# ScalarE's order inside a turn of the joint move and sum stage: lane one-hots first, copies of gathered rows second

**Profile.** The page is one execution under the profiler, slowest core; times in us unless marked ns, Lnnn a source line. Parts: engine busy times, 40 slices in busy tenths (PEclk is TensorE's granted clock), DMA queues, the critical chain, the costliest instruction groups (busy, mean ns, idle before and its releaser), DMA issues. The chain is left out here.

```text
span 10464.9 us, 252582 instructions
## 1 busy us (share of the span) xinstructions
PE 7337.2 (70%) x65650; PEld 6063.6 (58%) x65651; DVE 5917.6 (57%) x20529; ACT 3955.1 (38%) x13004; POOL 6244.1 (60%) x6304
## 2 busy tenths in 40 slices
PE   5999433355555555555555659999999999999996
PEld 4888411133333333333333548888888888888885
DVE  5888633366666666666666774444444444444444
ACT  4888321155555555555555941111111111111111
POOL 0000077777666666666665017777777777777773
PEclk9999755555555555555555555555555555555556
DMA  5940132254444444444443343333333333333332
GB/s 229 378 169 0 33 81 77 73 123 112 111 111 112 109 109 111 111 110 108 108 109 98 102 113 87 86 86 87 86 87 86 86 86 87 86 86 86 86 86 57
DMA packets 706637, 1085.09 MB, mean 104 GB/s; under 512 B 212289, under 2 KB 448148, under 8 KB 706295
## 3 DMA queue, kind: packets, MB, share of 16 engines
q1 hardware_dynamic: 506548, 774.81, 27.1%
q0 software_dynamic: 200000, 309.20, 11.1%
HBM read 757.38 MB, written 325.98 MB: 104 GB/s over the span
## 5 line engine op out<-in xcount | busy, mean ns | idle before, releaser
L999 POOL DMA_INDIRECT moved<-tables,place x3125 | 3116.7, 997 | 2432.0 <-issue 2009.8
L1367 POOL DMA_INDIRECT tables<-a_half,src_i x3125 | 3078.7, 985 | 1491.3 <-issue 951.7
L961 PE MATMUL ps_moved<-tables,lane_hot 128*128 128x64 bf16 x11250 | 1024.8, 239 | 1382.9 <-ACT lane_hot L988 972.9
L961 PEld LDWEIGHTS ps_moved<-tables,lane_hot 128*128 128x128 bf16 x11250 | 867.1, 126 | 1697.5 <-issue 1406.4
L1468 ACT ACTIVATE src_cols<-src_cols 128x640 f32<-128x640 f32 x625 | 460.5, 737 | 3513.7 <-DVE src_cols L1392 3513.7
L973 ACT ACTIVATE tables<-ps_rows,edge_cols 128x64 f32<-128x64 f32 x3125 | 709.7, 319 | 2405.5 <-PE ps_rows L944 1790.0
L1392 DVE TENSOR_TENSOR src_cols<-ps_pre,tables 128x640 f32<-128x640 f32 x625 | 515.2, 824 | 1823.5 <-DMA tables<-a_half,src_i 1823.5
L932 PE MATMUL ps_rows<-tables,dst_hot 128*128 x10830 | 742.1, 241 | 1099.7 <-DVE dst_hot L861 1088.7
L1487 PE MATMUL ps_msum<-tables,src_cols 128*128 128x64 f32 x6250 | 1498.2, 426 | 0.0
L1487 PEld LDWEIGHTS ps_msum<-tables,src_cols 128*128 128x128 f32 x6250 | 1380.7, 329 | 136.8 <-issue 136.8
L932 PEld LDWEIGHTS ps_rows<-tables,dst_hot 128*128 128x128 bf16 x10830 | 644.5, 128 | 1201.8 <-issue 1183.9
(11 more groups left out here) (224 smaller groups left out, 9665.5 us busy)
## 6 DMA issues: line engine op xcount, KB each, us to landing
tables<-in_dst SPq DMA_DIRECT2D x625, 320.0 KB
tables<-moved SPq DMA_DIRECT2D x1125, 162.5 KB
moved<-sums SPq DMA_DIRECT2D x281, 650.0 KB, 5.9
m_dst_rows<-in_dst SPq DMA_DIRECT2D x625, 160.0 KB
moved<-tables,place POOLq DMA_INDIRECT x3125
tables<-a_half,src_i POOLq DMA_INDIRECT x3125
b_rows<-b_half SPq DMA_DIRECT2D x625, 48.0 KB
base_rows<-tile_bases SPq DMA_DIRECT2D x625, 2.9 KB
```

The source lines that it names most:

```text
L961: last = pe.matmul(sum_at(t), hot[:, s, j, :], piece, start=(i == j == 0), stop=(i == 2 and j == G - 1))
L999: pool.indirect_dma_start(out=moved[:, :], out_offset=bass.IndirectOffsetOnAxis(ap=place[:, k, j:j + 1], axis=0), in_=rows[:, k, j, :], in ...
L1367: pool.indirect_dma_start(out=a_rows[:, s, j, :], out_offset=None, in_=a_dram[:, :], in_offset=bass.IndirectOffsetOnAxis(ap=src_i[:, s, j: ...
```

**Old kernel.**

| | us |
|---|---|
| median of 3 runs | 10469.5 (10469.41 to 10473.64) |
| the profiled execution: its own time | 10466.71 |
| the profiled execution: span from the first to the last instruction | 10464.9 |

**Reference program.**

```python
# layer 0, with row = src, col = dst, self loops added
deg    = segment_sum(w, row)
dinv   = deg ** -0.5
norm_w = dinv[row] * w * dinv[col]
agg    = segment_sum(norm_w[:, None] * x[col], row)
x      = layernorm(x + agg @ W.T + b)
# layer 1
m      = relu(concat([x[src], x[dst], edge_attr]) @ W1.T + b1) @ W2.T + b2
aggr   = zeros_like(x).at[dst].add(m)
x      = layernorm(x + gated_update(aggr, x))
```

**Modification.**

`over_turns` gets an argument `sums_first`. Where it is set, a turn that is not written apart runs the sums of step k ahead of the move k. ACT alone sets it. The order of all other engines stays, and so does ACT's own order in the first turn of a chunk, in chunk 0 and in the chunk with sums alone.

```diff
-def over_turns(eng, move, add, settle=None, load=None):
+def over_turns(eng, move, add, settle=None, load=None, sums_first=False):
...
             for k in range(MOVES):
-                if c < KC:
+                if c < KC and (apart or not sums_first):
                     move(i + c * TURNS, k, loaded)
                 if c and not apart:
                     for t in range(2 * k, min(2 * k + 2, SUMS)):
                         add(i + (c - 1) * TURNS, t, loaded)
+                if c < KC and not apart and sums_first:
+                    move(i + c * TURNS, k, loaded)
...
-            over_turns(act, move, add)
+            over_turns(act, move, add, sums_first=True)
```

**Outcome.** The kernel now needs 3.1% less time.

The changed kernel takes **10146.4 us** (median of four runs, 10143.0 to 10151.21) against 10471.6 us of the kernel before beside it (four runs): a ratio of 0.969, 95% interval 0.9673 to 0.9706. The forecast was 10123.5 us, with a range from 10085 to 10230. The direction and the range held; the time is 22.9 us longer than forecast. The profiled execution has a span of 10146.1 us, 318.8 less than before.

A forecast was written before the change was run, and what follows sets the result against it. Waits in a PE-ACT ring, not a busy engine, set the joint stretch's 3606 us; with POOL the limit, 2500 x 1.300 = 3250 plus 10 of waits gains 346 us: 10123.5 us, range 10085 to 10230.

The forecast's parts named there:

- POOL limits, and at most 341 us are to be had: Joint stretch: POOL waits 341 us for DVE's cast; without these waits POOL itself is the limit, 32.65 us a turn.
- The ring of PE and ACT: Joint steps: copies, one-hots, sum and next gather wait in series, 6.31 us; the new order cuts this.
- DVE is next, with 30.5 us a turn: Joint stretch: DVE's turn, 29.8 us plus 0.7 of remaining waits for places, lies under POOL's 32.65.
- DVE's rival: Joint stretch: DVE becomes the limit instead of POOL, 34 us a turn, gain 206 us, 10263 us; chance 0.15.
- What then stalls costs nothing: Joint stretch: ACT and DVE wait for older scatters, but POOL still has four groups, 26 us, against 5 to 10 a step.
- The sum: Joint stretch: 2500 scatters at 1.300 us, 3250 us, plus 10 us of waits; gain 346 us, 10123.5 us in all.
- upper bound: POOL's pace per scatter: at most the joint stretch's 1.306 us, the lower bound being chunk 0's 1.292.
- The waits at chunk starts: Joint stretch: POOL's remaining waits, between nothing and four times 9.2 us, 37 us; taken as 10.
- The rule against it: Two-input or two-port VectorE instructions can block GpSimd on a shared port pair; means differ by 14 ns a scatter, 35 us.
- the rival: Joint stretch: denser DVE work stretches every scatter to 1.32 us, 10929 us; decided from a 1.136 us mean; chance 0.04.

The follow-up runs named there:

- before_4of5: Kernel before, leaving out the scatter of each group's fifth tile, so four of five remain: 10291.6 us, ratio 0.9835.
- k0_only: Changed kernel with the new ACT order only in step 0 of a looped turn, steps 1 to 4 as before: 10342.96 us, ratio 0.9886.
- k1to4_only: Changed kernel with the new ACT order only in steps 1 to 4, step 0 as before: 10128.0 us, ratio 0.9678.
- after_again: The changed kernel run once more, nothing altered, beside a kernel before of 10442.3 us: 10119.0 us, ratio 0.9689.
- after_dve1: Changed kernel plus one VectorE instruction with two SBUF inputs and an unread result in each step of chunks 1 to 4: 10185.1 us, ratio 0.9753.
- split1: Changed kernel where in chunks 1 to 4 DVE makes one of five lane one-hots instead of two, ACT four: 10144.7 us, ratio 0.9717.
- after_dve2: Changed kernel plus two VectorE instructions with two SBUF inputs and unread results in each step of chunks 1 to 4: 10418.3 us, ratio 0.9975.

**Why the prediction was right, point by point.**

*POOL limits, and at most 341 us are to be had.* Right. POOL's waits went from 341 us to 0.1, and the stretch fell by 329. That POOL was not the limit before is shown by before_4of5: a fifth of POOL's work less, the same 36.0 us.

*The ring of PE and ACT.* Right. PE's waits for one-hots went from 964 to 23.6 us (forecast: under 150). k0_only and k1to4_only show that it is the rings in the steps, and not the turn's change: 1.2 us a turn for the one, the whole gain for the other four.

*DVE is next, with 30.5 us a turn.* Right: 30.64 with POOL's load taken off. The slack of about 2 us a turn under POOL is what kept DVE's rival away, and adding 2.9 us a turn to DVE brought the two about level.

*What then stalls costs nothing.* Right: ACT's 721 us and DVE's 185 us of waits for scatters, and no wait of POOL.

*The sum.* Here lie the 22.9 us. Two terms were a little off and in opposite directions. POOL's pace was taken at 1.300 us between 1.292 and 1.306, and came out at 3276.8 / 2500 = 1.311, **above the upper bound**: the mean scatter is 1.006 us, where the joint stretch of before had 1.000. That bound was not one. In the trace of before, 118 scatters of the stretch follow a wait of POOL and take 1.253 us on the mean (one is the 1.32 of the earlier trace rows); the other 2382 take 0.988. The first kind did go, as forecast, but now all 2500 take 1.006 on the mean, and 536 of them are over 1.0 us, where 486 were. A likely reason is that part of DVE's work fell into POOL's pauses before, where it held up no scatter; no run tests that by itself. This term was 27 us too short (3276.8 - 3250). The waits at chunk starts were taken at 10 us and are nil; that a full queue carried POOL over them fits, as ACT and DVE wait for scatters. That leaves 17 us in the joint stretch. Chunk 0, 6 us longer in this execution, and 4 us in untouched stages make it 27 for the profiled execution. The median lies 1.5 us below that execution, where the forecast put it 2.8 above, and so 22.9 remain. In the second execution, after_again, chunk 0 was 812.0 us, and there the changed kernel took 10119 us, with a ratio of 0.9689 all the same. The 384 us that the prediction gives the sums alone, from the last scatter on, were counted from 5694, some 8 us ahead of that scatter's end; from its end they are 374.3 in both kernels, and nothing hangs on it.

*The rule against it.* The Trainium skill, "SBUF — State Buffer", section "Who interferes with whom", names VectorE instructions with two SBUF inputs as those that contend with GpSimd's reads. The trace agrees that such instructions hold up scatters, each until its end: 408 of the 526 long scatters above. It does not single out the second input, since `dst_hot`, a `tensor_scalar` on one tensor, holds the other 118 in the same way. The same section counts `tensor_scalar` among the instructions that can enter a two-port mode, which would be a reason; no run here shows the mode. What the prediction got right is the size: the mean rose by 6 ns and not by the 136 that the rival needed, since four scatters in five are held by no such instruction. Some 0.1 us of POOL for each added instruction, as in after_dve1, is no fixed price: in split1 there is less VectorE work and the scatters are longer.

**What to carry to other kernels.**

Where two engines hand work to each other within a step, look for work of the next step that needs nothing from the partner, and put it ahead of the wait: here moving eight instructions ahead of six took 964 us of waits to 24. How much it brings is set by the next limit, and that can be read ahead of the change: add up each engine's turn without its waits, and take the longest; test it by taking work off that engine in both kernels. A pace that was measured while the engine had pauses need not hold without them: here 1.306 us became 1.311. A busy share leaves out register loads, so the engine with the highest share need not be the limit.

**What the runs showed of the hardware.**

- Scatters issued by POOL take 0.96 us at their shortest, and up to 1.45 in the changed kernel's joint stretch. A long one ends 0.83 us after the VectorE instruction that was under way when it started (526 of 536). Means over the joint stretch went from 1.000 us (before) to 1.047 (after_dve2) with nothing changed on POOL itself.
- DVE's change of turn takes 4.2 us where it is shown above and 6.1 at most (535 us in the stretch), without a wait for another engine; the code loads 20 registers from SBUF there. It is the largest piece of DVE's turn, 5.4 of 30.6 us on the mean, in which it does no work.
